# Cross attention with values and turned probabilities in high and low parts, and mask and maximum fused

**Trace summary.** The page is one execution under the profiler, slowest core; times in us unless marked ns, Lnnn a source line. Parts: engine busy times, 40 slices in busy tenths (PEclk is TensorE's granted clock), DMA queues, the critical chain, the costliest instruction groups (busy, mean ns, idle before and its releaser), DMA issues.

```text
span 2980.0 us, 47796 instructions
## 1 busy us (share of the span) xinstructions
PE 2716.9 (91%) x15794; PEld 2427.6 (81%) x15794; DVE 2012.0 (68%) x3921; ACT 1663.1 (56%) x4244; POOL 1809.6 (61%) x2193
## 2 busy tenths in 40 slices
PE   8699999987999999998599799999999995979998
PEld 7588788866888888876499688899888884869998
DVE  5477777755887888887456565767767776864334
ACT  2255555545888887776265365666656652643222
POOL 0277777743676666766156198999999995630000
PEclk9799999988999999999799899999999997989999
DMA  6635455454333323322421422222212212532101
GB/s 213 203 111 164 146 155 168 140 164 129 128 117 115 117 82 116 119 84 92 123 81 35 133 70 90 73 73 76 70 59 65 76 33 92 175 117 72 34 28 34
DMA packets 209284, 310.75 MB, mean 104 GB/s; under 512 B 47350, under 2 KB 104738, under 8 KB 206930
## 3 DMA queue, kind: packets, MB, share of 16 engines
q1 hardware_dynamic: 209042, 307.70, 32.9%
HBM read 211.27 MB, written 96.37 MB: 103 GB/s over the span
## 4 chain that ended last, share of the span: by engine, by line
PE 56%; POOL 14%; DVE 14%; issue 5%; DMA 5%; ACT 4%; SPq 1%; POOLq 0%; ACTq 0%; DVEq 0%
PE bank L171 10%; PE bank L172 10%; PE bank L173 10%; PE bank L1624 4%; POOL mh_quant_d L750 4%; PE bank L1608 2%; PE bank L1565 2%; POOL mh_quant_d L744 2%; POOL mh_quant_d L746 2%; POOL mh_quant_d L748 2%; POOL me_rl L3176 2%; PE bank L2094 2%; PE bank L2095 2%; PE bank L2111 2%; PE bank L2112 2%
## 5 line engine op out<-in xcount | busy, mean ns | idle before, releaser
L750 POOL TENSOR_TENSOR mh_quant_d<-mh_quant_a,mh_quant_d 128x512 f32<-128x512 f32 x208 | 283.5, 1363 | 17.4
L728 DVE TENSOR_REDUCE mh_quant_err<-mh_quant_d 128x8 f32<-128x512 f32 x256 | 173.7, 679 | 66.4 <-ACT mh_quant_d L825 64.4
L825 ACT ACTIVATE mh_quant_d<-mh_quant_d 128x512 f32<-128x512 f32 x256 | 161.8, 633 | 59.9 <-POOL mh_quant_d L750 59.8
L2324 POOL TENSOR_TENSOR fq_var<-fq_mv,eps_ln 100x1 f32<-100x1 f32 x16 | 3.7, 229 | 314.9 <-DVE fq_mv L2267 314.9
L1608 PE MATMUL bank<-ga_eT,ga_v 128*128 128x400 f32 (+1 forms) x384 | 168.1, 520 | 11.7 <-DVE ga_zl L1795 11.7
L744 POOL TENSOR_SCALAR mh_quant_d<-mh_quant_a 128x512 f32<-128x512 f32 x208 | 152.0, 731 | 44.0 <-DVE mh_quant_a L711 34.5
L1565 PE MATMUL bank<-ga_xt,ga_wqh 128*128 128x400 f32 x512 | 177.1, 408 | 1.6 <-DVE ga_xt L167 1.6
L1759 ACT ACTIVATE ga_e<-ga_e,ga_nm 100x361 f32<-100x361 f32 x256 | 152.7, 596 | 42.0 <-DVE ga_nm L1854 40.2
L783 POOL TENSOR_TENSOR ga_quant_d<-ga_quant_a,ga_quant_near 128x512 f32<-128x512 f32 x128 | 165.2, 1290 | 14.9 <-DVE ga_quant_err L728 4.5
L1882 POOL TENSOR_TENSOR ga_qrs<-ga_qms,minus_half 100x4 f32<-100x4 f32 x64 | 68.1, 1063 | 159.0 <-DVE ga_qms L1789 159.0
L1755 ACT ACTIVATE ga_e<-ga_e,ga_rs 100x361 f32<-100x361 f32 x256 | 152.6, 596 | 18.8 <-DVE ga_rs L1836 18.8
(11 more groups left out here) (435 smaller groups left out, 10332.5 us busy)
## 6 DMA issues: line engine op xcount, KB each, us to landing
keys_turned<-kv_kt SPq DMA_DIRECT2D x16, 1448.0 KB, 5.7
ga_kt<-keys_turned SPq DMA_DIRECT2D x64, 362.0 KB, 3.0
ga_xt<-x_turned SPq DMA_DIRECT2D x48, 400.0 KB, 4.9
mh_xt<-x_turned SPq DMA_DIRECT2D x48, 400.0 KB, 5.1
kv_rows<-qkv SPq DMA_DIRECT2D x50, 320.0 KB, 3.2
qkv<-m_rows SPq DMA_DIRECT2D x16, 960.0 KB
raw<-x SPq DMA_DIRECT2D x64, 200.0 KB
kv_ctx<-in_ctx SPq DMA_DIRECT2D x32, 256.0 KB, 4.7
```

The costliest lines, as they stand in the source:

```text
L728: nc.vector.tensor_reduce(self.of(self.err, i)[:, s, :], self.error(i, s), AX, ALU.add).then_inc(self.summed.sem, 1)
L750: nc.gpsimd.tensor_tensor(e, a[:], e, ALU.subtract).then_inc(self.diff.sem, 1)
L825: nc.scalar.activation(self.error(i, s), self.error(i, s), ACT.Square).then_inc(self.squared.sem, 1)
```

**Timings so far.**

| what | value |
|---|---|
| time before, median of 3 | 2986.93 us (2986.18 to 2987.51) |
| the profiled execution's own span | 2980.0 us |
| busy in the span: PE, DVE, ACT, POOL | 91%, 68%, 56%, 61% |
| stage ga, first mask add to last exponential | 706 to 1408 us |
| L1759, exponential, 800 to 1200 us | 148 units, 596 ns each |
| L1848, mask add on DVE, 800 to 1200 us | 148, mean 590 ns |
| L1608, values by probabilities, whole span | 384 records, 168.1 us |
| chain that ended last, by engine | PE 56%, POOL 14%, DVE 14% |
| 240 to 760 us (mostly kv): PE, DVE, POOL busy | 477.06, 374.86, 344.15 of 520 us |

**Task.**

```python
q = rmsnorm(heads(x @ Wq + bq), qn_w)        # 16 heads of 128
k = rmsnorm(heads(ctx @ Wk + bk), kn_w)      # 4 heads, each serves 4 query heads
v = heads(ctx @ Wv + bv)                     # 4 heads
scores = q @ k.T / sqrt(128) + mask          # mask: 100 x 361
probs = softmax(scores)
x = layernorm(x + (probs @ v) @ Wo)
...
# last sublayer: w_fc is quantised block by block, 16 trial scales each
```

**Modification.** Values are stored in high and low parts (twice the bytes), made by ScalarE and a new VectorE subtraction in kv. The turned probabilities are split the same way: ScalarE copies the high part, VectorE subtracts. The product of the two becomes three matmuls. The mask add and the maximum become one VectorE instruction over a mask that GpSimd scales for each unit by the inverse of that unit's query factor. To make room, the quantiser writes its result over its input, the residual shares the buffers of x, and two rings of kv shrink.

```diff
-last = nc.tensor.matmul(out_bank(m)[:, 0:N], v[m % 3][0:kk, c, :], eT[m % 2][0:kk, c, :], start=c == 0, stop=c == 2, ...)
+last = mm3(out_bank(m)[:, 0:N], v[m % 3][0:kk, c, 0, :], v[m % 3][0:kk, c, 1, :], eh[m % 2][0:kk, c, :],
+           el[m % 2][0:kk, c, :], c == 0, c == 2)
...
 # ScalarE, loop step n
-nc.scalar.activation(eT[o // 4 % 2][:, :, cols(o % 4)], turn_bank[...], ACT.Copy).then_inc(copied.sem, 1)
+copy_hi(eh[o // 4 % 2][:, :, cols(o % 4)], turn_bank[...]).then_inc(e_hi.sem, 1)
...
-since(act, maxed, n)
-nc.scalar.activation(E[n % 4][:, 0:S2], ..., ACT.Exp, bias=nm[n % 4][:], accum_out=sm[n % 4][:])
+since(act, masked, n)
+nc.scalar.activation(E[n % 4][:, 0:S2], ..., ACT.Exp, bias=nm[n % 4][:], scale=-1.0, accum_out=sm[n % 4][:])
...
 # VectorE, loop step n
-if j == 0:
-    since(dve, q_rs, GH * g + hh)
-nc.vector.scalar_tensor_tensor(out=E[n % 4][:, 0:S2], in0=score_bank[n % 2][0:S, 0:S2],
-                               scalar=qrs[g % 2][:, hh, j:j + 1], in1=small["mask"][:], op0=ALU.mult, op1=ALU.add)
+since(dve, mask_scaled, n)
+nc.vector.tensor_tensor_reduce(out=E[n % 4][:, 0:S2], in0=score_bank[n % 2][0:S, 0:S2], in1=qmask[n % MR][:],
+                               scale=qrs[g % 2][:, hh, j:j + 1], scalar=3.0e38, op0=ALU.add, op1=ALU.min,
+                               accum_out=nm[n % 4][:]).then_inc(masked.sem, 1)
 if sum_at(n) is not None:
     query_mean(sum_at(n), n)
-since(dve, masked, n)
-nc.vector.tensor_reduce(nm[n % 4][:], E[n % 4][:, 0:S2], AX, ALU.max, negate=True).then_inc(maxed.sem, 1)
+if 3 <= n < NU + 3:
+    since(dve, e_hi, o)
+    sub_lo(el[...], turn_bank[...], eh[...]).then_inc(copied.sem, 1)
...
 # GpSimd
+since(pool, q_pow, h)
+nc.gpsimd.tensor_tensor(qiv[g % 2][:, hh, :], qms[h % 2][:], qrs[g % 2][:, hh, :], ALU.mult).then_inc(q_rs.sem, 1)
+def scale_mask(n):
+    if j == 0:
+        since(pool, q_rs, GH * g + hh)
+    since(pool, masked, n - MR)                      # MR = 2
+    nc.gpsimd.tensor_scalar(qmask[n % MR][:], small["mask"][:], qiv[g % 2][:, hh, j:j + 1], -1.0, ALU.mult, ALU.mult)
 for n in range(NT):
     if n < NU and sum_at(n) is not None:
         query_rs(sum_at(n))
+    if n + 1 < NU:
+        scale_mask(n + 1)
     ...                                              # qz.pool_unit: half a quantiser trial
...
 # kv: ScalarE copies the high part of the values, and VectorE
+sub_lo(v[j % 2][0:kk, :, n, 1, :], v_bank[...], v[j % 2][0:kk, :, n, 0, :]).then_inc(v_made.sem, 1)
```

More of the change, by code:

```diff
@@ L645, in __init__ @@
             self.whole = sb(n("whole"), wide, I8, ctx)[:]
-            self.out = self.w if self.mixed else [sb(n("out"), wide, F32, ctx) if depth == 2 else self.a[0]] * 2
+            self.out = self.w if depth == 2 else self.a * 2
             self.tab = sb(n("tab"), [P, 2, 16], F32, ctx)
@@ L812, in after @@
             if 2 in parts:
-                if self.depth == 2 and i and not self.mixed:
-                    dve.wait_ge(self.out_in.sem, 16 * self.out_in.at(i - 1, "w"))
                 step(nc.vector.tensor_tensor(out, w, self.rscale[:].unsqueeze(2).broadcast_to(wide), ALU.mult), "mult")
@@ L828, in decoder @@
     kt_d = dram("keys_turned", (NKV, B, P, 2, S2E))
-    v_d = dram("values", (NKV, B, P, 3, HD))
+    v_d = dram("values", (NKV, B, P, 3, 2, HD))
     def kv_and_attend():
@@ L845, in kv_and_attend @@
         SH = 3
-        LR, OR, XR = 5, 4, 3
+        LR, OR, XR = 5, 3, 3
         last_quad = [-(-S * H * (b_ + 1) // (P * QU)) - 1 for b_ in range(B)]
@@ L869, in kv_and_attend @@
         kraw = [sb(f"{ph}_kraw{n}", [P, W], F32, ctx) for n in range(4)]
-        ksq = [sb(f"{ph}_ksq{n}", [P, W], F32, ctx) for n in range(2)]
+        ksq = sb(f"{ph}_ksq", [P, W], F32, ctx)
         kss, kms, krs = ([sb(f"{ph}_{c}{n}", [P, NKV], F32, ctx) for n in range(2)] for c in ("kss", "kms", "krs"))
         kt = [sb(f"{ph}_kt{n}", [P, NKV, 2, S2E], F32R, ctx) for n in range(2)]
-        v = [sb(f"{ph}_v{n}", [P, NKV, 3, HD], F32, ctx) for n in range(2)]
+        v = [sb(f"{ph}_v{n}", [P, NKV, 3, 2, HD], F32R, ctx) for n in range(2)]
         L = [sb(f"{ph}_rows{n}", [P, QU, ROW], F32, ctx) for n in range(LR)]
@@ L896, in kv_and_attend @@
         turned_c, k_full, v_full, k_turned = one("ctx_turned"), one("k_full"), one("v_full"), one("k_turned")
-        c_hi, c_lo, k_sq, k_hi, v_made = one("ctx_hi"), one("ctx_lo"), one("k_squared"), one("k_hi"), one("v_made")
+        c_hi, c_lo, k_sq, k_hi, v_hi, v_made = (one(n) for n in ("ctx_hi", "ctx_lo", "k_squared", "k_hi", "v_hi", "v_made"))
         k_made, k_sum, k_mean, k_pow, k_norm, k_lo = (one(n) for n in ("k_made", "k_sum", "k_mean", "k_pow", "k_norm",
@@ L971, in do_sp @@
                     since(sp, v_made, c - 1)
-                    vd = v_d[:, j, :, :, :].rearrange("v p n d -> p v n d")
-                    sp.dma_start(vd[:, :, 0:2, :], v[j % 2][:, :, 0:2, :]).then_inc(v_out[j % 2].sem, 16)
-                    sp.dma_start(vd[0:KEYS[2], :, 2, :], v[j % 2][0:KEYS[2], :, 2, :]).then_inc(v_out[j % 2].sem, 16)
+                    vd = v_d[:, j, :, :, :, :].rearrange("v p n c d -> p v n (c d)")
+                    vs = f32(v[j % 2][:]).rearrange("p v n c d -> p v n (c d)")
+                    sp.dma_start(vd[:, :, 0:2, :], vs[:, :, 0:2, :]).then_inc(v_out[j % 2].sem, 16)
+                    sp.dma_start(vd[0:KEYS[2], :, 2, :], vs[0:KEYS[2], :, 2, :]).then_inc(v_out[j % 2].sem, 16)
                 if 2 <= c <= NS + 1 and steps[c - 2][1] == 2:
@@ L1102, in ctx_hi, with value_hi @@
                     .then_inc(c_hi.sem, 1)
-            def v_copy(s):
+            def value_hi(s):
                 j, n = steps[s]
@@ L1109, in v_copy @@
                     since(act, v_out[j % 2], j // 2 - 1)
-                nc.scalar.activation(v[j % 2][0:kk, :, n, :], v_bank[0:kk, :].rearrange("p (h d) -> p h d", h=NKV),
-                                     ACT.Copy).then_inc(v_made.sem, 1)
+                copy_hi(v[j % 2][0:kk, :, n, 0, :], v_bank[0:kk, :].rearrange("p (h d) -> p h d", h=NKV)).then_inc(v_hi.sem, 1)
             def key_hi(s):
@@ L1141, in do_act @@
                 if 1 <= c <= NS:
-                    v_copy(c - 1)
+                    value_hi(c - 1)
                 if 1 <= s <= NQ:
@@ L1158, in do_act @@
                     act.wait_ge(k_made.sem, k_made.upto(c))
-                    since(act, k_sum, c - 2)
-                    nc.scalar.activation(ksq[c % 2][0:kk, :], kraw[c % 4][0:kk, :], ACT.Square).then_inc(k_sq.sem, 1)
+                    since(act, k_sum, c - 1)
+                    nc.scalar.activation(ksq[0:kk, :], kraw[c % 4][0:kk, :], ACT.Square).then_inc(k_sq.sem, 1)
                 if s in out_at:
@@ L1195, in key_lo, with value_lo @@
                                                op0=ALU.mult, op1=ALU.subtract).then_inc(k_lo.sem, 1)
+            def value_lo(s):
+                j, n = steps[s]
+                kk = rows(s)
+                dve.wait_ge(v_hi.sem, v_hi.upto(s))
+                sub_lo(v[j % 2][0:kk, :, n, 1, :], v_bank[0:kk, :].rearrange("p (h d) -> p h d", h=NKV),
+                       v[j % 2][0:kk, :, n, 0, :]).then_inc(v_made.sem, 1)
             def copy_q(n):
@@ L1244, in do_dve @@
                     ctx_lo(c + 1)
+                if 1 <= c <= NS:
+                    value_lo(c - 1)
                 if s == 4:
@@ L1279, in do_dve @@
                     since(dve, k_mean, c - 2)
-                    nc.vector.tensor_reduce(kss[o][0:kk, :], ksq[o][0:kk, :].rearrange("p (h d) -> p h d", h=NKV),
+                    nc.vector.tensor_reduce(kss[o][0:kk, :], ksq[0:kk, :].rearrange("p (h d) -> p h d", h=NKV),
                                             AX, ALU.add).then_inc(k_sum.sem, 1)
@@ L1289, in do_dve @@
                     small_wait(dve)
-                    nc.vector.scalar_tensor_tensor(out=gain[:], in0=small["qn"][:], scalar=float(HD) ** -0.5,
+                    nc.vector.scalar_tensor_tensor(out=gain[:], in0=small["qn"][:], scalar=-float(HD) ** -0.5,
                                                    in1=small["kn"][:], op0=ALU.mult, op1=ALU.mult).then_inc(made.sem, 1)
@@ L1336, in kv_and_attend @@
                    + [at_in, biased, turned_a, a_hi, a_lo, a_full, added, stats_made, mv_made, eps_added, rstd_made, normed]
-                   + [made, turned_c, k_full, v_full, k_turned, c_hi, c_lo, k_sq, k_hi, v_made, k_made, k_sum, k_mean,
+                   + [made, turned_c, k_full, v_full, k_turned, c_hi, c_lo, k_sq, k_hi, v_hi, v_made, k_made, k_sum, k_mean,
                       k_pow, k_norm, k_lo, turned_qk, q_out, k_out, scored, maxed, negated, exped, turned, copied,
@@ L1366, in cross_attention @@
         kt = [sb(f"{ph}_kt{n}", [P, 2, S2E], F32R, ctx) for n in range(3)]
-        v = [sb(f"{ph}_v{n}", [P, 3, HD], F32, ctx) for n in range(3)]
+        v = [sb(f"{ph}_v{n}", [P, 3, 2, HD], F32R, ctx) for n in range(3)]
         qh, ql = ([sb(f"{ph}_q{s}{n}", [P, GH, N], F32R, ctx) for n in range(2)] for s in "hl")
```

(70 more changed lines are left out.)

**Predicted.** TensorE bounds the cross attention; GpSimd's floor rises level with it at 41.8 us a group. Remaining waits make 43.8 us, 10 us over the stage; keys and values add 3: together +13 us, 3000 us, range 2966 to 3034.

**Outcome.** The edit cost 1.4% of the run time.

The changed kernel takes 3028.28 us (median; 3022.97 to 3031.82) beside 2986.55 us before: a ratio of 1.0143, 95% interval 1.0128 to 1.0157. That is 42 us slower, where 13 us were forecast.

The account below looks back on a forecast made before the run.

Parts of the forecast that it names:

- the side: Whole kernel: the change makes it slower, chance 0.52, against faster 0.34 and within 0.2% 0.14.
- GpSimd turns the change to a loss: Cross attention: scaled masks and small products add about 10 us a group on GpSimd; stage 10 us longer.
- the forecast sum: GpSimd in cross attention, per group: 29.8 us busy and 10 added; with 2 us of hand-overs, about 41.8.
- the four small products: GpSimd in cross attention: four small products with 16 masks of 0.54 us make about 10 us a group.
- About seven of the nine microseconds a group that GpSimd waits for VectorE's mean can be filled: Cross attention: 2 us of GpSimd's 9 us of waits stay, so a group takes 43.8 us, 0.6 us more.
- TensorE's product gets 23 us shorter: Cross attention: three split matmuls (0.57 us) replace a plain one (0.69), 0.12 us off each of 192, 23 us.
- The maximum that goes and the subtraction that comes cancel on VectorE: Cross attention: VectorE loses a 529 ns maximum and gains a 0.45 us subtraction; no change that counts.
- Three microseconds for keys and values, all from 48 subtractions on VectorE: Key and value stage: 48 subtractions of about 0.7 us mostly find room beside TensorE; 3 us allowed.
- the doubled store: DMA: the doubled values cost only DMA that has room, at a share of 0.33; no time added.

**Why the prediction had the side right and the size wrong.**

The main cause, outright: the 256 scaled masks that were put on GpSimd cost the cross attention 37 us, through GpSimd's time and not through the hand-over. Without them the stage took 691.4 us, with all of them made but read by nobody 728.7 us, with the whole change 728.2 us, and before the change 697.7 us.

- *GpSimd turns the change to a loss.* Right, and with it the side. The forecast added 10 us of work a group of 16 units to GpSimd's 29.8. Measured, it is busy for 350.51 of 400 us at 45.4 us a group, which is 39.8 us: the forecast sum, in part by luck. A mask took 600 ns where 470 were put, the four small products took less than was put for them, and the rest of GpSimd's work a little less than before.
- *About seven of the nine microseconds a group that GpSimd waits for VectorE's mean can be filled, and with 2 us of hand-overs only 4 us stay idle.* This is the step that failed. The forecast was a group of 43.8 us; 5.6 us stayed idle (45.4 less 39.8), 2.9 us of them waits for the mean (25.2 us in 400) and 2.7 us other gaps, and the stage lost 30.5 us instead of 10. Behind the number, the sum let GpSimd's work count only where it rises above TensorE's 41.8 us a group. The runs show no such threshold. With masks for every second unit GpSimd was still idle for 20% of the time (318.94 of 400 us busy), and the stage already took 709.0 us, half of the full loss. The reason, as the chain of one turn of the changed kernel reads: GpSimd's next trial comes behind the mask and holds ScalarE's square, and with it the division, the exponential, the next maximum and the next mean, for which GpSimd then waits. Of the chain of waits from 800 to 1200 us GpSimd holds 3 us with no mask, 74 with half, 105 with all unread, and 140 in the changed kernel. That marks the path and not the price: it holds 92 us in the kernel with neither masks nor subtractions, the fastest. A mask at another place of GpSimd's program was not tried, so that the order is what costs is argued from the chain, and not shown by a run.
- *TensorE's product gets 23 us shorter.* Right. From the start of the turn of the probabilities to the start of the second product behind this one, where no wait lies between, the median is 1.14 us before and 1.02 us in the kernel without scaled masks and subtractions: 0.12 us for each of 192 products, 23 us. In that kernel the stage took 673.7 us, 24.0 less than before, and TensorE was 96% busy; that leaves about 1 us for the fused maximum, which was not tried apart. From starts in the timeline before, a plain 32-bit product costs 0.69 us, against 0.18 to 0.19 us for a split one, a ratio of about 3.7. The Trainium skill, "FP8 and Floating Point Precision", section "TensorE Precision Notes", has a true 32-bit product take four passes; the trace comes near it.
- *The maximum that goes and the subtraction that comes cancel on VectorE.* As work, yes: 529 ns went, 466 came (0.45 us was forecast). As a wait, no. The bank of turned probabilities is now free only after VectorE's subtraction, so TensorE waits for it: 30.3 us in 400 after the change and 19.8 with the masks gone, where before the change it waited 1.0 us for ScalarE's copy. Removing the subtractions as well took the stage from 691.4 to 673.7 us, that is 17.7 us; with the masks still there, removing it gave only 5. The forecast had no such term.
- *Three microseconds for keys and values, all from 48 subtractions on VectorE.* Too few: 11.3 us in the profiled run, and the cross attention begins 13.7 us later. The subtractions themselves were sized well: outside the two stretches where a weight chunk of the quantiser changes hands, the stage took 414.5 us before and 417.0 to 418.8 in the kernels with them, 414.2 without. The term at nothing was the doubled store, for which the forecast saw room on the DMA from a share of 0.33; that share is the cross attention's, and in this stage it was 0.50 (160 to 600 us). Without the subtraction, but with the doubled store, the stage still took 499.3 us, and with the plain store, the rings shrunk as in the change, 494.1. Of these 5 us the larger part lies where the quantiser's transfers queue behind the store of values: VectorE waited 4.59 us for a weight chunk, where it was 1.67 before. The kernels with both took 499.9 to 504.9 us. The slowest was the profiled run of the change, with a mean granted clock of 0.98 from 160 to 600 us where the two fastest of them had 1.00 (2.4 GHz), so part of the rest may be the clock.

Summed for the cross attention, in this order: 697.7 - 24.0 (product and fused maximum) + 17.7 (subtraction) + 37.3 (masks) - 0.5 (the change against the unread masks) = 728.2 us. The order matters: with no subtraction the masks cost 49.5 us (673.7 to 723.2), and with the masks there the subtraction costs 5.0. The masks are the larger cost either way. With 13.7 us of later start that is 44.2 of the 47.9 us between the two profiled executions (41.7 by the medians); the other 3.7 us fall behind the cross attention and were not followed up.

The Trainium skill, "Perfetto Trace Analysis", section "Identifying the Most-Contended Engine", finds the bottleneck by occupancy, of GpSimd too, and judges TensorE by the busy share of its weight loads, among others. By that rule TensorE comes first in the kernel with half the masks (weight loads for 353.16 of 400 us, 88%) and GpSimd, at 80%, behind it. The measurement decides: those masks on GpSimd had already lengthened the stage by 17.6 us.

**What to carry to other kernels.**

Idle time of an in-order engine is not all room: a wait that stands at a fixed place in a loop through other engines is part of that loop. Here a quarter of the added work came through as time, although the engine had idle time left, so follow whom the work behind it releases before counting it as free. When one engine's copy frees a shared bank and a second engine gets a subtraction behind it, the bank is held longer even if the second engine's total work does not grow. Read the DMA's room in the stage that pays for the transfer, and look at what queues behind it. A dead copy of the suspected work, which nobody reads, parts an engine's time from the hand-over in one run, and half of it tells a threshold from a slope.

**What was not expected of the hardware.**

154 us of extra work on GpSimd (256 masks of 600 ns) lengthened the stage by 37 us, and half the masks by 17.6 us: about a quarter of the work, at either dose. The fused mask and maximum shows as two records on VectorE, 591 ns and an accumulator read of 82 ns, together less than the 590 and 529 ns of the two instructions that it replaces. The same scaled mask took 562 to 1092 ns, 573 in the middle, within one run.
